# A mixture-of-experts block with attention: pauses after GpSimd's stores, and routing work of the second expert stage moved to other steps

### Which function is being tuned?

```python
x = x + 0.5 * ffn(layernorm(x))      # x: 16 sequences x 256 tokens x 128, float32
x = x + attn(layernorm(x))           # 16 heads of 8, rms-normed and roped q and k
x = x + 0.5 * ffn(layernorm(x))

def ffn(x):                          # 4096 tokens, 8 experts, D_FF = 512
    e = argmax(x @ Wr.T + br)        # one expert for each token
    h = relu(x @ W1[e].T + b1[e])
    return h @ W2[e].T + b2[e]

def attn(x):
    q, k, v = heads(x @ wq.T), heads(x @ wk.T), heads(x @ wv.T)
    q, k = rope(rms(q)), rope(rms(k))
    return softmax(q @ k.T / sqrt(8) + 1) @ v  -> @ wproj.T
```

### Which lines change?

Four things are changed. GpSimd pauses (a memset of 352 columns that nothing reads) after each store into `slots`, and for 480 columns after the scatters 0 to 3. The steps of the routing lots, of the stores, of the three weight copies on VectorE and of the beginning of the second stage are moved by zero to four steps, and the count of each lot always comes right after the scores of its step. The second half of `more_tiles` is taken out of step 63 and done between the operations of tiles 1 to 5 of the second expert stage (`more_table`). ScalarE's three first weight copies come ahead of its first evacuation in the first stage, five filler matmuls stand there in place of two, and at step 58 `small_copy` comes ahead of the second exponential.

```diff
-LARGEST_AT = {38: 0, 48: 1, 59: 2}
-TIES_AT = {39: 0, 49: 1, 59: 2}
-PICK_AT = {42: 0, 50: 1, 59: 2}
-SEEN_AT = {43: 0, 51: 1, 59: 2}
-RANK_AT = {45: 0, 52: 1, 62: 2}
-POOL_SLOT_AT = {45: 0, 54: 1, 62: 2}
-DRAIN_AT, WEIGHTS_AT = 29, 59
-STORE_AT = {45: (0,), 47: (1, 2), 48: (3, 4), 50: (5, 6), 51: (7, 8), 52: (9, 10), 53: (11,),
-            54: (12, 13), 55: (14, 15), 56: (16, 17), 57: (18, 19),
+LARGEST_AT = {38: 0, 50: 1, 59: 2}
+TIES_AT = {39: 0, 51: 1, 59: 2}
+PICK_AT = {42: 0, 51: 1, 59: 2}
+SEEN_AT = {46: 0, 54: 1, 59: 2}
+RANK_AT = {47: 0, 55: 1, 61: 2}
+POOL_SLOT_AT = {47: 0, 55: 1, 61: 2}
+DRAIN_AT, WEIGHTS_AT = 29, 61
+STORE_AT = {48: (0,), 49: (1,), 50: (2,), 51: (3, 4), 52: (5, 6), 53: (7, 8), 54: (9, 10), 55: (11,),
+            56: (12, 13), 57: (14, 15), 58: (16, 17), 59: (18, 19),
             62: (20, 21), 63: (22, 23, 24), 64: (25,)}
-TABLE_AT, SCALE_AT, MORE_AT = 58, 61, 62
+TABLE_AT, SCALE_AT, MORE_AT = 58, 62, 63
...
+LONG_PAUSE = 480
-FILL_FIRST, FILL_START = (22, 2), 3
+FILL_FIRST, FILL_START = (22, 5), 3
...
@@ place @@
                     XX[:, j, 0:ROW], None,
                     bounds_check=N_EXP * CAP - 1, oob_is_err=False).then_inc(lot_out[i], 16)
+                pause()
@@ scatter @@
                     bounds_check=N_TILES * P - 1, oob_is_err=False).then_inc(ring_moved[t % R_X2], 16)
+                if t <= STORES_BEHIND:
+                    pause(LONG_PAUSE)
...
@@ step, on TensorE @@
-                if n in RANK_AT and n % 2:
+                if n in RANK_AT:
                     rank(RANK_AT[n])
...
@@ begin and run, on ScalarE @@
-                    w_copy(0)
+                    for t in range(R_WS):
+                        w_copy(t)
+
+                def run():
                     x_evacuate(0)
-                    for t in range(1, R_WS):
-                        w_copy(t)
-
-                def run():
-                    if k:
-                        x_evacuate(0)
...
@@ more_tiles, on VectorE @@
+            def more_table(t, place):
+
                 tiles = slice(FIRST_FULL, FULL)
                 wide = [P, FULL - FIRST_FULL, N_EXP]
-                tt_(ExpC[:, tiles], End[:].unsqueeze(1).to_broadcast(wide),
-                    Start[:, 0:FULL - FIRST_FULL].unsqueeze(2).to_broadcast(wide), ALU.is_le)
-                link(ts_(Gap[:], Gap[:], float(CAP), None, ALU.add))
-                nc.vector.tensor_reduce(ExpF[:, tiles], ExpC[:, tiles], AX, ALU.add)
...
+                if (t, place) == (1, 0):
+                    settled()
+                    mark(tt_(ExpC[:, tiles], End[:].unsqueeze(1).to_broadcast(wide),
+                             Start[:, 0:FULL - FIRST_FULL].unsqueeze(2).to_broadcast(wide), ALU.is_le))
+                    mark(ts_(Gap[:], Gap[:], float(CAP), None, ALU.add))
+                if (t, place) == (2, 1):
+                    settled()
+                    mark(nc.vector.tensor_reduce(ExpF[:, tiles], ExpC[:, tiles], AX, ALU.add))
+                if (t, place) == (3, 0):
+                    settled()
+                    ts_(Exp2I[:, tiles], ExpF[:, tiles], float(N_EXP - 1), None, ALU.min).then_inc(slots_ready, 1)
...
+                if (t, place) == (5, 0):
+                    settled()
+                    ts_(OffI[:, tiles], OffF[:, tiles], Done[:, 0:1], float(N_EXP * CAP), ALU.add, ALU.min).then_inc(offs_ready, 1)
...
@@ step, on VectorE @@
-                if n in RANK_AT and n % 2:
+                if n in RANK_AT:
                     lot_take(RANK_AT[n])
...
-                if n in RANK_AT and n % 2 == 0:
-                    lot_take(RANK_AT[n])
-                if n == WEIGHTS_AT:
-                    weights()
...
                 if n == TABLE_AT:
                     full_table()
+                if n == WEIGHTS_AT:
+                    weights()
```

More of the change, by code:

```diff
@@ L232, in program @@
         Zero = sb("Zero", [P, HD])
-        Unread = sb("Unread", [P, PAUSE])
+        Unread = sb("Unread", [P, LONG_PAUSE])
         HL = sb("HL", [P, 2, 2, SEQ_TILES, N_HEAD, 4, HD], F32R)
@@ L424, in program @@
             if n in RANK_AT:
-                use(6 if n % 2 else 7, "rank", RANK_AT[n])
+                use(6, "rank", RANK_AT[n])
         use(7, "rank", len(ROUTE_LOTS) - 1)
@@ L1141, in step @@
                     values(n - 1)
-                if n in RANK_AT and n % 2 == 0:
-                    rank(RANK_AT[n])
                 if group(n + QKT_LEAD) and n < 0:
@@ L1259, in begin @@
                     act.wait_ge(w1_in, 16 * 2)
-                    w_copy(0)
-                    x_evacuate(0)
-                    for t in range(1, R_WS):
+                    for t in range(R_WS):
                         w_copy(t)
                 def run():
-                    if k:
-                        x_evacuate(0)
+                    x_evacuate(0)
                     for t in range(S_TILES):
@@ L1396, in step @@
                     second_copy(n - 1)
-                if not late(n) and n not in FILL_MAXIMA:
+                if not late(n):
                     small_copy(n)
@@ L1402, in step @@
                     exps(n, 1)
-                if n in FILL_MAXIMA:
-                    small_copy(n)
                 if group(n - 1) and n % 2 == 0:
@@ new lines, in more_table @@
+                if (t, place) == (2, 1):
[4 more added lines that the diff above has]
+                    ts_(Exp2I[:, tiles], ExpF[:, tiles], float(N_EXP - 1), None, ALU.min).then_inc(slots_ready, 1)
+                    mark(tt_(ExpC[:, tiles], ExpC[:, tiles], Gap[:].unsqueeze(1).to_broadcast(wide), ALU.mult))
+                if (t, place) == (4, 0):
+                    settled()
+                    mark(nc.vector.tensor_reduce(OffF[:, tiles], ExpC[:, tiles], AX, ALU.add))
+                    mark(ts_(End[:], End[:], float((FULL - FIRST_FULL) * P), None, ALU.min))
@@ new lines, in more_table @@
+                if (t, place) == (4, 2):
+                    settled()
+                    mark(tt_(OffF[:, tiles], OffF[:, tiles], Start[:, 0:FULL - FIRST_FULL], ALU.add))
+                if (t, place) == (5, 0):
+                    settled()
+                    ts_(OffI[:, tiles], OffF[:, tiles], Done[:, 0:1], float(N_EXP * CAP), ALU.add, ALU.min).then_inc(offs_ready, 1)
+                    nc.vector.tensor_copy(Taken[:, 0:1], End[:, 0:1])
+                    mark(tt_(Taken[:, 1:N_EXP], End[:, 1:N_EXP], End[:, 0:N_EXP - 1], ALU.subtract))
@@ L1640, in route @@
+                if (t, place) == (5, 2):
+                    dve.wait_ge(offs_ready, 2)
+                    settled()
+                    mark(tt_(Done[:, 0:N_EXP], Done[:, 0:N_EXP], Taken[:], ALU.add))
             def route():
@@ L1773, in run @@
                         if k:
+                            more_table(t, 0)
                             last_lot(t, 0)
@@ L1777, in run @@
                         if k:
+                            more_table(t, 1)
                             last_lot(t, 1)
@@ L1783, in run @@
                                 step(*DRAIN[t])
+                            more_table(t, 2)
                             last_lot(t, 2)
```

### What did one profiled run look like?

The page is one execution under the profiler, slowest core; times in us unless marked ns, Lnnn a source line. Parts: engine busy times, 40 slices in busy tenths (PEclk is TensorE's granted clock), DMA queues, the critical chain, the costliest instruction groups (busy, mean ns, idle before and its releaser), DMA issues.

```text
span 461.4 us, 13980 instructions
## 1 busy us (share of the span) xinstructions
PE 419.0 (91%) x4123; PEld 313.4 (68%) x4123; DVE 374.3 (81%) x992; ACT 350.3 (76%) x815; POOL 327.3 (71%) x528
## 2 busy tenths in 40 slices
PE   7889999989888899999999999999888989999996
PEld 4347999878665555655656556656555549998996
DVE  4895787998797788888898888998887786876774
ACT  4416777787756798999999889998777877776773
POOL 8019898888857879868687477557967634677756
PEclk9999999999999899999999999999999999999999
DMA  7882334252100000000000000000001122133310
GB/s 208 264 298 58 84 97 148 70 175 63 31 26 11 14 26 9 14 9 14 14 9 9 3 1 4 5 3 1 20 28 44 37 67 62 54 104 100 97 40 22
DMA packets 28649, 27.02 MB, mean 59 GB/s; under 512 B 5684, under 2 KB 25947, under 8 KB 28018
## 3 DMA queue, kind: packets, MB, share of 16 engines
q1 hardware_dynamic: 24034, 17.65, 12.9%
q0 software_dynamic: 4544, 8.49, 6.8%
HBM read 16.56 MB, written 12.71 MB: 63 GB/s over the span
## 4 chain that ended last, share of the span: by engine, by line
PE 48%; DVE 22%; issue 13%; ACT 8%; DMA 3%; POOL 2%; DVEq 1%; SPq 1%; POOLq 1%; ACTq 0%
PE PS L932 10%; PE PS L916 10%; DVE Smax L1897 9%; PE PS L1063 7%; PE PS L1016 5%; PE PS L1039 5%; ACT Pt L1306 3%; PE PS L998 3%; PE PS L982 3%; DVE St L1463 2%; PE PS L905 2%; PE PS L1093 1%; ACT QkT L1200 1%; DVE HsT L1740 1%; DMA XX<-x 1%
## 5 line engine op out<-in xcount | busy, mean ns | idle before, releaser
L1897 DVE TENSOR_REDUCE Smax<-PS 128x4 f32<-128x1024 f32 x128 | 156.1, 1224 | 32.2 <-PE PS L1016 31.2
L1306 ACT ACTIVATE Pt<-PS 128x1024 f32<-128x1024 f32 x128 | 126.2, 1024 | 18.5 <-PE PS L1039 15.3
L932 PE MATMUL PS<-W,HsT 128*128 x624 | 84.1, 278 | 2.0 <-DVE Ys L1751 2.0
L916 PE MATMUL PS<-XsT,Ws 128*128 128x128 f32 x624 | 83.2, 276 | 0.7 <-ACT XsT L1200 0.5
L916 PEld LDWEIGHTS PS<-XsT,Ws 128*128 128x128 f32 x624 | 76.4, 192 | 4.3 <-ACT XsT L1200 1.4
L932 PEld LDWEIGHTS PS<-W,HsT 128*128 128x128 f32 x624 | 76.1, 192 | 4.3 <-issue 3.4
L1063 PE MATMUL PS<-Pt,Vg 128*32 128x256 f32 x1024 | 68.5, 385 | 0.5 <-DVE Lg L1919 0.3
L730 POOL TENSOR_TENSOR HL<-Rn,Zero 128x512 fp32r<-128x512 f32 x28 | 35.4, 1284 | 37.5 <-DVE Rn L1880 35.9
L1016 PE MATMUL PS<-QkT 24*128 24x256 f32 x512 | 59.6, 305 | 1.9 <-DVE Smax L1897 1.7
L638 POOL DMA_INDIRECT Pt<-rows,TokI x39 | 40.5, 1038 | 28.4 <-DVE TokI L1692 19.8
L1016 PEld LDWEIGHTS PS<-QkT 24*128 24x128 f32 x512 | 40.0, 184 | 27.6 <-ACT Pt L1306 22.8
(11 more groups left out here) (277 smaller groups left out, 727.7 us busy)
## 6 DMA issues: line engine op xcount, KB each, us to landing
AtCol<-slots SPq DMA_DIRECT2D x39, 65.5 KB, 1.8
rows<-XX SPq DMA_DIRECT2D x8, 288.0 KB, 4.3
XX<-x SPq DMA_DIRECT2D x8, 256.0 KB, 4.5
W<-w1T SPq DMA_DIRECT2D x2, 1024.0 KB, 6.1
W<-w2T SPq DMA_DIRECT2D x2, 1024.0 KB, 9.1
mid<-mid_second SPq DMA_DIRECT2D x1, 1472.0 KB
mid<-Ys SPq DMA_DIRECT2D x16, 64.0 KB
QkT<-NmaxT SPq DMA_DIRECT2D x64, 4.0 KB
```

Source lines behind the costliest of these rows:

```text
L916: last = nc.tensor.matmul(PS[:, h_bank(n) + c // 2, (c % 2) * P:(c % 2 + 1) * P], Ws[:, n % R_WS, c * P:(c + 1) * P], XsT[:, n % 2, :], st ...
L932: last = nc.tensor.matmul(PS[:, y_bank(n), 0:P], HsT[:, n % 2, c, :], W2[:, ds(e * D_FF + c * P, P)], start=(c == 0), stop=(c == FC - 1))
L1306: nc.scalar.activation(Pt[:, m % 2, 2 * pair:2 * pair + 2, :, :].rearrange("p h c t -> p (h c t)"), PS[:, score_bank(m, pair):score_bank(m ...
L1897: nc.vector.tensor_reduce(Smax[:, b % 2, :, at:at + 33:32].rearrange("p t h -> p h t"), PS[:, max_bank(m, pair):max_bank(m, pair) + 2, :]. ...
```

### How fast was the old version?

| | |
|---|---|
| median of 3 runs | 462.95 us (462.36 to 463.23) |
| profiled execution | 463.23 us, span 461.4 us |
| PE busy | 419.0 us (91%) |
| DVE busy | 374.3 us (81%) |
| ACT busy | 350.3 us (76%) |
| POOL busy | 327.3 us (71%) |
| granted TensorE clock, mean | 0.994 |

### What was predicted before the run?

The prediction took TensorE to bound the second expert stage, with its few gaps moving the end. It summed 462.95 - 2.3 (earlier start) + 2.6 (pauses) - 0.5 (landing) = 462.75 us and predicted 462.7 us, range 460.6 to 464.4.

### What happened to the run time?

Change in run time: +1.3%.

The changed kernel takes 469.37 us (467.75 to 470.47, 4 runs) against 462.65 us before (461.99 to 463.23, 4 runs): ratio 1.0132, 95% interval 1.0106 to 1.0157, about 6 us slower. The profiled execution took 467.86 us with a span of 466.1 us, 4.7 us more than before.

What follows compares the result with a forecast made beforehand.

Steps and rivals of the forecast that it cites:

- A gain of 2.3 us from the earlier gaps: Ahead of the second expert stage: less TensorE idling starts the stage and GpSimd's chain 2.3 us earlier.
- The steps and the split table bring 1.7 us: TensorE's gap between 365 and 380 us: moving table work and weight copies wins 1.7 of 2.34 us idle.
- the smaller parts 0.6: ScalarE's copies ahead of the first evacuation and the later routing steps: 0.6 us more won, an estimate.
- A pause adds 0.33 us and a long one 0.45: GpSimd's last-lot stores go from 1.27 to 1.60 us each; four scatters each take 0.45 us more.
- 2.6 were in the sum: GpSimd's chain at the last lot's stores and scatters 0 to 3: pauses lengthen it by 2.0 + 0.6 = 2.6 us.
- The landings get shorter by 0.5 us: Tile 19's load: its 2.96 us landing may shorten by 0.5 us when stores and scatters are spread, an estimate.
- TensorE bounds the stage, and only its gaps move the end: Second expert stage: TensorE is the bound, and its few gaps, at 365 to 380 us and tile 19, move the end.
- The strongest way to the other side: Only 1 us of early gaps won, no landing shorter, tile 19 comes 1.6 us later: 464.5 us; slower had chance 0.35.

### Why was the prediction wrong?

The main cause is the pauses of GpSimd behind its stores and scatters. The changed kernel with all of them taken out and everything else left in took 462.14 us (ratio to the kernel before 0.9987, interval 0.9967 to 1.0006) where the changed kernel took 469.37 (1.0132, interval 1.0106 to 1.0157).

- *A gain of 2.3 us from the earlier gaps, so that the expert stage and GpSimd's chain start earlier.* This is the step that failed. The sum left out the pauses behind the stores of the first lots and looked at VectorE alone. Tile 0 of the stage can only be loaded when the last store of the second lot has landed. Nineteen pauses stand ahead of that store, and they stretched the way from the first store to it from 37.77 to 41.01 us. With the pauses it started at 373.11 us, without them at 370.28; the first load went out at 376.75 and at 374.05. The later steps had already moved the store from 364.98 to 370.28, which costs nothing by itself, but left no room for the pauses. TensorE idled 2.60 us ahead of the first transpose, and the first scatter started at 396.58 us, 2.8 us later than before (393.76) and not 2.3 earlier. The later steps are not needed for the pauses to cost: the kernel before with nothing but the pauses added took 466.70 us (ratio 1.0088, interval 1.0054 to 1.0121). There the first load came in time, and in its trace the pauses held up another item of GpSimd's queue, the variance of the third lot, for which ScalarE and behind it TensorE waited (a gap of 2.29 us).
- *The steps and the split table bring 1.7 us and the smaller parts 0.6.* In the trace without pauses TensorE was busy 13.56 of the 15 us from 365 to 380 us, where it had been 12.66, and the stage's first up-matmuls began 1.0 us earlier (377.30 against 378.34). So at most about 1 us was won in the place of 2.3, and the measured time showed no gain outside its interval. That the two changes win it is likely and not shown, as the two traces also differ by stretches at half clock early on.
- *A pause adds 0.33 us and a long one 0.45.* This held nearly. With a pause a store followed at about 1.55 us (412.22 to 413.77) where it had been 1.28, and a scatter with the long pause at 1.65 (400.00 to 401.65), so 0.27 and 0.37 us. From scatter 0 to scatter 4 it took 18.75 us against 16.59, so 2.16 us more, where 2.6 were in the sum.
- *The landings get shorter by 0.5 us.* The landing of tile 19's load went from 2.96 to 1.85 us, so the gain was twice the estimate, but it did not come from spreading stores and scatters, as the prediction had it. The same load landed in 1.89 us in the changed kernel without any pause and in 2.05 us in the kernel before with the pauses alone, and in no trace but that of the kernel before did it take over 2.1. The 2.96 us were one slow landing. That this term had the right sign says nothing for the reason given. The landing of scatter 4, which was not in the sum, took 2.42 us in the changed kernel against 3.03 before; it was 3.07 without pauses and 3.00 in the kernel before with pauses, so the pauses alone do not shorten it.
- *TensorE bounds the stage, and only its gaps move the end.* This held nearly before and not after. GpSimd has one drain at tile 27 and twelve scatters behind it, at 1.28 us each. Before, it had caught up near the end and waited for VectorE again. In the changed kernel its last scatter started 4.63 us later, TensorE's last matmuls only 3.26 us: the end is GpSimd's queue, and nearly all of scatter 4's delay of 4.98 us reaches it. The slack before was only about 1 us: from scatter 4 to the last scatter it took 48.21 us there, and 47.2 to 47.3 in the four traces in which GpSimd had a backlog to the end (without pauses, with the early pauses, the kernel before with pauses, and the late pauses with the gap filled). The changed kernel took 47.86, with 0.75 us more idle time at the drain.
- *The clock was not in the sum.* With the pauses only behind the last lot's stores and the scatters 0 to 3 the kernel took 466.60 us, and eight filler matmuls in its 2.02 us gap at tile 19 kept the clock at 2.4 GHz and brought 464.49 (ratios 1.0090 and 1.0048). The traces show 1.3 to 1.5 us of gain behind the gap. In the changed kernel itself the half clock behind the first gap cost nothing that could be seen: with that gap filled the third tile's up-matmuls began 9.30 us behind the first load's issue, as without, since VectorE was the later one. The Trainium skill, "TensorE: Matmul & The Clock Gate", section "HAM oscillation — how this bites in real kernels", tells of a kernel in which a wait of TensorE for a transfer sends the clock back to its low level for the work behind the wait; the gap of 2.02 us at tile 19, behind a load, with a clock of 0.60 from 417 to 421 us agrees, while one of 2.08 us in the kernel before with pauses was followed by the full clock.

The strongest way to the other side had been put at 464.5 us, with a late tile 19 alone. That is nearly what the late pauses do when the clock is kept up (464.49 us with the fillers at tile 19). The other half, the late tile 0, was missing: pauses behind the stores of the first three lots alone took 467.00 us (ratio 1.0103, interval 1.0049 to 1.0157).

What stays open is how the two halves add up. Alone the late and the early pauses cost 4.5 and 4.9 us over the 462.14 us without pauses, together 6.7 by the ratios, and the intervals are 1 to 2.5 us wide to each side. The trace of the changed kernel had a gap of 1.54 us at tile 19 and the full clock behind it, that of the late half 2.02 us and the half clock, which fits; no run tells it apart from the spread of the runs.

### What carries over to other kernels?

A delay behind a queue instruction is paid by everything that stands later in that engine's queue, so count it on every path that goes through the queue: here the first load, the variance of a lot, the load of tile 19, and the last scatter. Moving work of an engine later takes room out of the path of whatever waits for it; such a move can cost nothing by itself and leave no room for the next small delay. And where a slower engine drains a backlog at the end, ask first whether it had caught up before: that tells whether a delay reaches the end.

### What did the runs show of the hardware?

A pause hides a part of the gap behind an indirect DMA. The memset takes 0.41 us, but a store with it follows only about 0.28 us later than one without, since the idle time ahead of a store goes from 0.30 to 0.17 us at the same time. The Trainium skill, "DMA: Bandwidth & Descriptors", section "SWDGE vs HWDGE vs iDMA", says that descriptors of transfers issued from GpSimd are computed in software on that engine; the trace agrees in that each store of 128 rows keeps GpSimd itself for 0.97 to 1.21 us.

The granted clock does not fall behind every gap of TensorE. Behind idle times of 1.03 and 1.54 us it stayed at 1.00; with 2.29, 2.60 and 2.80 us it fell to half, in the idle time or behind it. Three gaps at tile 19 were 2.02, 2.08 and 2.08 us long: behind the first (late pauses) and the second (the changed kernel with its first gap filled) it fell, and behind the third (the kernel before with pauses) it stayed at 1.00.

It can also fall without a long gap. In the kernel before it was 0.57 from 152 to 156 us, where TensorE had waited only 0.89 and 0.66 us; the kernel before with pauses, which does the same work up to there, has the same two waits and a clock of 1.00 (first row the kernel before, second row the kernel before with pauses):

```profile
152.00:156.00 4.00, 3.69 (x23) 2.49 (x23) 1.98 (x3) 2.01 (x8) 2.21 (x3) 0.57 0.05 16
152.00:156.00 4.00, 3.27 (x36) 1.95 (x36) 3.35 (x4) 3.16 (x10) 2.20 (x4) 1.00 0.07 17
```

Every trace but that of the kernel before with pauses has such a stretch at this place or between 16 and 24 us, of 3 to 8 us. It shifts all that follows: ahead of 366 us the kernel before with pauses was 1.4 us ahead of the kernel before (364.26 against 365.64). So times taken from the start of two traces compare only to within one or two us, and a distance inside one trace is the better measure.
